# Channel-first x with centred q weights, and separate signals for q's high and low stores

**Profile.** One profiled execution on the slowest core, in us unless ns is written; L12 is line 12 of the kernel. 1 busy time (PEld: TensorE's weight loads), 2 busy tenths in 40 slices (PEclk: granted clock), 3 DMA queues, 4 the chain that ended last, 5 costly groups with the idle time before them and its releaser, 6 DMA issues.

```text
span 795.7 us, 16998 instructions
## 1 busy us (share of the span) xinstructions
PE 754.7 (95%) x5615; PEld 636.0 (80%) x5615; DVE 625.4 (79%) x1379; ACT 562.9 (71%) x781; POOL 181.0 (23%) x185
## 2 busy tenths in 40 slices
PE   6748899999999999999999999999999999999998
PEld 6736779788787979788797978879797888878687
DVE  5737788888888888888888798888888888877453
ACT  4618777777867777786767777776777778676732
POOL 3312032222203222220312222030222222031230
PEclk9769999999999999999999999999999999999999
DMA  8777659394775939486684939667593957639100
GB/s 242 151 113 152 93 154 137 117 146 111 150 120 144 130 122 144 104 162 116 146 120 141 134 109 158 127 134 112 151 147 109 142 120 151 116 106 135 32 28 26
DMA packets 89478, 100.47 MB, mean 126 GB/s; under 512 B 9060, under 2 KB 63576, under 8 KB 89432
## 3 DMA queue, kind: packets, MB, share of 16 engines
q1 hardware_dynamic: 88694, 99.55, 65.0%
q10 hardware_dynamic: 754, 0.53, 0.3%
HBM read 69.22 MB, written 30.83 MB: 126 GB/s over the span
## 4 chain that ended last, share of the span: by engine, by line
PE 54%; DMA 17%; DVE 11%; issue 10%; SPq 4%; ACT 2%; POOL 1%; ACTq 0%; DVEq 0%; POOLq 0%
PE A L866 17%; PE F L866 11%; DMA QR<-qd 7%; PE F L990 4%; PE F L992 4%; PE F L991 4%; PE ST L918 4%; DMA kd<-k_lo 3%; DMA qd<-q_lo 3%; DVE g_lo L594 3%; PE ST L936 3%; PE A L945 3%; DVE xT_hi L638 2%; SPq L247 2%; PE A L961 2%
## 5 line engine op out<-in xcount | busy, mean ns | idle before, releaser
L508 ACT ACTIVATE probs<-ST 78x512 f32<-78x512 f32 x256 | 137.7, 588 | 61.2 <-PE ST L936 57.9
L990 PE MATMUL F<-w_hi,g_hi 128*128 128x256 f32 x480 | 138.5, 289 | 0.0
L594 DVE TENSOR_TENSOR g_lo<-g_f,g_hi 128x512 fp32r<-128x512 f32 x128 | 111.1, 868 | 32.9 <-ACT g_hi L542 30.1
L992 PE MATMUL F<-w_hi,g_lo 128*128 128x256 f32 x480 | 133.9, 279 | 0.0
L991 PE MATMUL F<-w_lo,g_hi 128*128 128x256 f32 x480 | 133.8, 279 | 0.0
L528 ACT ACTIVATE QM<-mask_u 77x2048 fp32r<-77x2048 uint8 x64 | 116.9, 1897 | 0.0
L423 POOL TENSOR_TENSOR xin<-xin,projb 128x1024 f32<-128x1024 f32 x16 | 38.2, 2390 | 317.9 <-DMA xin<-in_x 317.9
L936 PE MATMUL ST<-QM,KM 127*78 127x256 f32 x512 | 93.2, 294 | 5.4 <-ACT probs L508 2.2
L990 PEld LDWEIGHTS F<-w_hi,g_hi 128*128 128x128 f32 x480 | 90.3, 188 | 6.2 <-issue 6.2
L991 PEld LDWEIGHTS F<-w_lo,g_hi 128*128 128x128 f32 x480 | 90.5, 189 | 0.0
L936 PEld LDWEIGHTS ST<-QM,KM 127*78 127x78 f32 x512 | 58.9, 146 | 39.6 <-ACT probs L508 25.9
(11 more groups left out here) (168 smaller groups left out, 1859.4 us busy)
## 6 DMA issues: line engine op xcount, KB each, us to landing
QM<-qd SPq DMA_DIRECT2D x48, 512.0 KB, 14.4
xa<-in_x SPq DMA_DIRECT2D x16, 512.0 KB, 3.9
qd<-q_hi SPq DMA_DIRECT2D x32, 256.0 KB, 2.3
qd<-q_lo SPq DMA_DIRECT2D x32, 256.0 KB, 2.3
xin<-in_x SPq DMA_DIRECT2D x16, 512.0 KB, 5.2
QR<-qd SPq DMA_DIRECT2D x16, 480.0 KB, 5.2
out<-xin SPq DMA_DIRECT2D x30, 256.0 KB, 7.3
KM<-kd SPq DMA_DIRECT2D x48, 156.0 KB, 6.8
```

What stands on the lines that cost most here:

```text
L508: act.activation(probs[:, quad % NSLOT, 2 * (p % 2):2 * (p % 2) + 2], ST[p % 2][0:MX].rearrange("p (h n) -> p h n", n=N), ACT.Exp, scale=S ...
L594: return dve.tensor_tensor(dst, src, hi.bitcast(F32), ALU.subtract)
L990: pe.matmul(dst, g_hi[:, k, tok], w2_hi[:, k], start=(k == 0), stop=False)
L992: last = pe.matmul(dst, g_lo[:, k, tok], w2_hi[:, k], start=False, stop=(k == HC - 1))
```

**Timings so far.**

- time, median of 3 runs: 797.01 us (796.49 to 797.86)
- span of the profiled execution: 795.7 us
- PE (TensorE matmul) busy: 754.7 us, 95%
- DVE (VectorE) busy: 625.4 us, 79%
- ACT (ScalarE) busy: 562.9 us, 71%
- POOL (GpSimd) busy: 181.0 us, 23%
- DMA: 100.47 MB, mean 126 GB/s
- granted TensorE clock, 0 to 53 us: 0.80
- the same, 53 to 100 us: 0.97
- the same, 372 to 417 us: 1.00

**Reference program.**

```python
def layer_norm(x, w, b):
    mu = jnp.mean(x, axis=-1, keepdims=True)
    var = jnp.var(x, axis=-1, keepdims=True)
    return (x - mu) * jax.lax.rsqrt(var + EPS) * w + b
xq = layer_norm(x, qn_w, qn_b)
ctx = layer_norm(context, cn_w, cn_b)
q = (xq @ q_w).reshape(B, N, H, D)
kv = (ctx @ kv_w).reshape(B, M, 2, H, D)
k, v = (kv[:, :, 0], kv[:, :, 1])
attn = jnp.einsum('bnhd,bmhd->bhnm', q, k) * scale
attn = jnp.where(xa_mask[:, None, :, :], neg, attn)
attn = jax.nn.softmax(attn, axis=-1)
out = jnp.einsum('bhnm,bmhd->bnhd', attn, v).reshape(B, N, C)
x = x + out @ proj_w + proj_b
h = layer_norm(x, n2_w, n2_b)
h = jax.nn.gelu(h @ fc1_w + fc1_b, approximate=False) @ fc2_w + fc2_b
return x + h
```

**Change tried.** x is handed over a second time, channel-first per pair (xT). x's mean is no longer subtracted from x: the mean over the input channels is subtracted from q's scaled weights once, at the start. The reciprocal deviation of each token is spread over all partitions by four transposes (scale_rows) and multiplied into xT by VectorE. The token-first x is still loaded, for the statistics, into the memory of o_tok. q's high and low stores signal apart and the low store of the second half is issued behind the gather for the maxima. GpSimd's two bias additions stand elsewhere.

```diff
--- before.py
+++ after.py
@@ memory @@
-        xa = sb("xa", [P, TT, C])
+        xs = sb("xs", [P, KC, TN])
...
         hn = o_tok[:].rearrange("p q n e -> p (q n e)").rearrange("p (t c) -> p t c", c=C)
+        xa = hn
...
-        XT = (A[3], A[1])
+        SCALE_ROWS = A[2]
+        FIRST_SCALE_ROWS = A[3]
+        W_MEAN = (F[0], F[1])
...
-        QM_LOADS, QR_LOADS, K_STORES, Q_STORES = 6 * 16, 6 * 16, 2 * 16, 4 * 16
+        QM_LOADS, QR_LOADS, K_STORES, Q_STORES = 6 * 16, 6 * 16, 2 * 16, 2 * 16
@@ SyncE @@
             def load_xa(j):
...
-                sp.wait_ge(xT_mm, KC * j)
-                sp.dma_start(xa[:], x_rows(j)).then_inc(xa_loaded, 16)
+                sp.wait_ge(stats_done, (TT + NB) * j)
+                sp.wait_ge(hT_mm, least(KC * (j - 2)))
+                sp.dma_start(xa, x_rows(j)).then_inc(xa_loaded, 16)
+
+            def load_xT(j):
...
+                sp.wait_ge(xT_lo_done, KC * j)
+                sp.dma_start(xs[:], xT.rearrange("j (k p) n -> p (j k) n", p=P)[:, bass.ts(j, KC), :]).then_inc(xT_loaded, 16)
...
-            def store_q(j, g):
-                for part, src, done in ((0, q_hi, q_hi_done), (1, q_lo, q_lo_done)):
-                    sp.wait_ge(done, G * j + g + 1)
-                    sp.dma_start(qd[part, g * P:(g + 1) * P], src[:, g].bitcast(F32)).then_inc(q_stored, 16)
+            def store_q_high(j, g):
+                sp.wait_ge(q_hi_done, G * j + g + 1)
+                sp.dma_start(qd[0, g * P:(g + 1) * P], q_hi[:, g].bitcast(F32)).then_inc(q_hi_stored, 16)
+
+            def store_q_low(j, g):
+                sp.wait_ge(q_lo_done, G * j + g + 1)
+                sp.dma_start(qd[1, g * P:(g + 1) * P], q_lo[:, g].bitcast(F32)).then_inc(q_lo_stored, 16)
 
             def gather_q_for_maxima(j):
-                sp.wait_ge(q_stored, Q_STORES * (j + 1))
+                sp.wait_ge(q_hi_stored, Q_STORES * (j + 1))
...
             load_ctx(0)
             load_xa(0)
-            for dst, src in ((raw_kv, kv_w), (raw_q, q_w)):
+            load_xT(0)
+            for dst, src in ((raw_q, q_w), (raw_kv, kv_w)):
...
                 if prep:
                     store_k(j + 1)
-                    store_q(j + 1, 0)
+                    store_q_high(j + 1, 0)
+                    store_q_low(j + 1, 0)
                     gather_k_for_maxima(sp, j + 1)
-                    store_q(j + 1, 1)
+                    store_q_high(j + 1, 1)
                     gather_q_for_maxima(j + 1)
+                    store_q_low(j + 1, 1)
                     gather_k_for_scores(sp, j + 1)
                     gather_q_for_scores(j + 1)
+                if ahead:
+                    load_xT(j + 2)
@@ GpSimd @@
             def add_proj_b(j, par):
                 pool.wait_ge(xin_loaded, 16 * (j + 1))
+                pool.wait_ge(g_lo_done, HC * j)
...
             def body(j, par, mlp, prep, ahead):
                 add_proj_b(j, par)
-                if mlp:
-                    add_fc2_b(j - 1, 1 - par)
                 low_o(j, 0)
                 low_o(j, 1)
                 if ahead:
                     rstd_x(j + 2)
                 rstd_h(j, 0)
                 rstd_h(j, 1)
+                add_fc2_b(j, par)
             pairs_of(pool, body)
-            add_fc2_b(PAIRS - 1, 1)
@@ ScalarE @@
-            for hi, raw, nw in ((kvw_hi, raw_kv, 2), (qw_hi, raw_q, 0)):
-                for k in range(KC):
-                    act.activation(hi[:, k], raw[:, k], ACT.Copy, scale=vecs[:, nw, k:k + 1]).then_inc(w_hi_done, 1)
+            for k in range(KC):
+                act.activation(w_q[:, k], raw_q[:, k], ACT.Copy, scale=vecs[:, 0, k:k + 1]).then_inc(w_q_done, 1)
+            for k in range(KC):
+                act.activation(kvw_hi[:, k], raw_kv[:, k], ACT.Copy, scale=vecs[:, 2, k:k + 1]).then_inc(w_hi_done, 1)
+            for k in range(KC):
+                act.wait_ge(w_centred, k + 1)
+                act.activation(qw_hi[:, k], w_q[:, k], ACT.Copy).then_inc(w_hi_done, 1)
@@ VectorE @@
-            def normalise_x(j):
-                dve.wait_ge(rstd_step, 2 * (j + 1))
-                for t in range(TT):
-                    dve.tensor_scalar(xa[:, t], xa[:, t], moms[:, t, 0:1], rstd[:, t:t + 1],
-                                      ALU.subtract, ALU.mult).then_inc(xn_done, 1)
+            def scale_x(j, rows):
+                dve.wait_ge(rows_mm, j + 1)
+                dve.wait_ge(xT_loaded, 16 * (j + 1))
+                for k in range(KC):
+                    dve.tensor_tensor(xs[:, k], rows[:], xs[:, k], ALU.mult).then_inc(xs_done, 1)
...
-            def xT_split(j, k):
-                n = KC * j + KC - k
-                dve.wait_ge(xT_mm, n)
-                dve.tensor_copy(xT_hi[:, k], XT[k][:]).then_inc(xT_hi_done, 1)
-                dve.wait_ge(xT_hi_done, n)
-                low(xT_lo[:, k], XT[k][:], xT_hi[:, k]).then_inc(xT_lo_done, 1)
+            def xT_split(j):
+                dve.wait_ge(xs_done, KC * (j + 1))
+                dve.wait_ge(f1_mm, least(HC * (j - 1)))
+                for k in range(KC):
+                    dve.tensor_copy(xT_hi[:, k], xs[:, k]).then_inc(xT_hi_done, 1)
+                for k in range(KC):
+                    dve.wait_ge(xT_hi_done, KC * j + k + 1)
+                    low(xT_lo[:, k], xs[:, k], xT_hi[:, k]).then_inc(xT_lo_done, 1)
...
             normalise_ctx(0)
-            normalise_x(0)
+            scale_x(0, FIRST_SCALE_ROWS)
+            for k in range(KC):
+                dve.wait_ge(w_mean_mm, 1)
+                dve.tensor_tensor(w_q[:, k], w_q[:, k], W_MEAN[0][:, 0:C], ALU.subtract).then_inc(w_centred, 1)
...
-                g_low(j, 2)
+                for k in range(2, HC - 4):
+                    g_low(j, k)
                 if ahead:
-                    normalise_x(j + 2)
-                for k in range(3, HC - 2):
+                    scale_x(j + 2, SCALE_ROWS)
+                for k in range(HC - 4, HC - 2):
                     g_low(j, k)
@@ TensorE @@
-            def xT(j, k):
-                pe.wait_ge(xn_done, TT * (j + 1))
+            def scale_rows(j, bank):
+
+                pe.wait_ge(rstd_step, 2 * (j + 1))
                 for t in range(TT):
-                    last = pe.transpose(XT[k][:, t * P:(t + 1) * P], xa[:, t, k * P:(k + 1) * P], ident[:])
-                last.then_inc(xT_mm, 1)
+                    last = pe.transpose(bank[:, t * P:(t + 1) * P], rstd[:, t:t + 1].to_broadcast([P, P]), ident[:])
+                last.then_inc(rows_mm, 1)
...
+            scale_rows(0, FIRST_SCALE_ROWS)
+            pe.wait_ge(w_q_done, KC)
+            for k in range(KC):
+                last = pe.matmul(W_MEAN[0][:, 0:C], average[:, 0], w_q[:, k], start=(k == 0), stop=(k == KC - 1))
+            last.then_inc(w_mean_mm, 1)
+            cT(0)
...
                 if prep:
+                    pe.wait_ge(xs_done, KC * (j + 2))
                     cT(j + 1)
                     pe.wait_ge(shiftT_done, j + 1)
-                    xT(j + 1, 1)
-                    pe.wait_ge(gelu_done, least(HC * j - 1))
-                    xT(j + 1, 0)
...
                 if prep:
+                    pe.wait_ge(gelu_done, least(HC * j - 1))
                     q_proj(j + 1, 0)
...
+                    if ahead and k == 4:
+                        pe.wait_ge(v_done, j + 2)
+                        scale_rows(j + 2, SCALE_ROWS)
```

More of the change, by code:

```diff
@@ L7, with xattn_block @@
 from contextlib import ExitStack
-def xattn_block(nc, x, ctx, maskT, qn_w, qn_b, cn_w, cn_b, n2_w, n2_b, q_w, kv_w, proj_w, proj_b,
+def xattn_block(nc, x, xT, ctx, maskT, qn_w, qn_b, cn_w, cn_b, n2_w, n2_b, q_w, kv_w, proj_w, proj_b,
                 fc1_w, fc1_b, fc2_w, fc2_b, out):
@@ L110, in xattn_block @@
             raw_q, raw_kv, raw_p = raw("raw_q", KC, C), raw("raw_kv", KC, 2 * C), raw("raw_p", G, C)
+            w_q = raw("w_q", KC, C)
+            average = raw("average", 1, P)
             pat_m, pat_r = raw("pat_m", 1, MX), raw("pat_r", 1, MX)
@@ L163, in xattn_block @@
         rstd_step = sem("rstd_step")
-        xn_done = sem("xn_done")
+        xT_loaded = sem("xT_loaded")
+        rows_mm = sem("rows_mm")
+        xs_done = sem("xs_done")
+        w_q_done = sem("w_q_done")
+        w_mean_mm = sem("w_mean_mm")
+        w_centred = sem("w_centred")
         cn_done = sem("cn_done")
@@ L170, in xattn_block @@
         cT_lo_done = sem("cT_lo_done")
-        xT_mm = sem("xT_mm")
         xT_hi_done = sem("xT_hi_done")
@@ L180, in xattn_block @@
         k_stored = sem("k_stored")
-        q_stored = sem("q_stored")
+        q_hi_stored = sem("q_hi_stored")
+        q_lo_stored = sem("q_lo_stored")
         v_mm = sem("v_mm")
@@ L274, in load_xa @@
                     sp.wait_ge(consts, CONSTS)
-                sp.wait_ge(xT_mm, KC * j)
-                sp.dma_start(xa[:], x_rows(j)).then_inc(xa_loaded, 16)
+                sp.wait_ge(stats_done, (TT + NB) * j)
+                sp.wait_ge(hT_mm, least(KC * (j - 2)))
```

(60 more changed lines are left out.)

**Outcome.** The kernel now needs 6.8% more time.

| | before | after |
|---|---|---|
| time, median of 4 runs each | 796.75 us (795.87 to 797.86) | 851.68 us (850.75 to 853.94) |
| ratio, 95% interval | | 1.068 (1.066 to 1.071) |
| span of the profiled execution | 795.7 us | 849.5 us |
| PE busy | 754.7 us, 95% | 765.8 us, 90% |
| DVE busy | 625.4 us, 79% | 590.2 us, 69% |

A forecast was written before the change was run, and what follows sets the result against it. The prediction took TensorE to bound the kernel away from the ramp, so savings there count in full. Sum: 797.0 - 6.7 - 5 + 2 = 787.3 us; forecast 787 us, 8 times in 10 between 779 and 795.

The forecast's parts named there:

- the separate signal saves only about 0.4 us of issue: At q's stores before the gather for the maxima: high store issued ahead of low, so signalling apart saves about 0.4 us.
- strongest way to end slower: New 512 KB loads and GpSimd's add beside VectorE's work hold up each pair 1 us: about 802 us; chance slower 0.08.
- The second term: TensorE's wait for q's gather ahead of the maxima, 6.5 us in ten waits: 5 us of it counted as saved.
- The first term: Ahead of the scores, eight transposes of x dropped, four of scale rows added: 0.42 us less per pair, 6.7 us altogether.
- The third term: At the start, xT needed before the weights and one more round for q's weights: guessed 2 us more.

**Why the prediction was wrong.**

The main cause: the low store of q's second half, moved behind the gather for the maxima, lands too late for ScalarE's write of the attention output. That output (high part oT_hi, low part oT_lo) lies over q's memory, and ScalarE waits for q's high and low stores before it writes. In the changed kernel ScalarE waited 61.9 us for this store, and TensorE 40.4 us for oT_lo; a pair lasts 49.14 us and not 45.89. With the store put back ahead of the gather alone, the kernel took 797.95 us in place of 851.68. With the store left late, the output's low part moved to other memory and ScalarE's wait for the low store dropped, it took 798.27 us. With the late store alone in the kernel before, it took 869.7 us, against 799.44 us. All three agree.

The loss has two parts in the traces. Against the kernel with the store put back, TensorE's idle time grew from 45.7 to 83.7 us, and its busy time from 751.4 to 765.8 us for the same 5,555 instructions, at a mean granted clock of 0.960 and not 0.976. The clock accounts for that second part in size, by an estimate from these numbers: (1 - 0.960) x 849.5 less (1 - 0.976) x 797.1 is 15 us. So about 14 of the 52 us between the two spans are the same work at a lower clock, and the rest is waiting.

- **The step that failed: "the separate signal saves only about 0.4 us of issue".** The prediction looked at the gather alone, as the one reader that waits for the stores. The diff moves the low store to the other side of the gather, and three waits still ask for it: SyncE's ahead of the gather for the scores, ScalarE's before it writes the next q, and ScalarE's before it writes the attention output. The prediction's sum had no term for any of them, and the last one cost the time. The profile before showed how little room there was: the low store landed at 391.64 and the output's write started at 391.71. A wait of 61.9 / 15 = 4.1 us in a pair came of it. The forecast was 787 us, with a range of 779 to 795 us. Its strongest way to end slower, about 802 us, was new loads and GpSimd's moved add; the kernel with channel-first x and those additions, but the old order and waits of the stores, took 799.77 us (ratio 0.9992, 0.9958 to 1.0026), so these did not do it.
- **The second term: 5 of the 6.5 us that TensorE waits for q's gather were to come back.** That wait did go: 0.5 us is left in the changed kernel, 1.1 us with the store put back, and 3.4 us where the gather waits for the low stores too. The subtraction for the low part of an MLP activation (g_lo), which took 2.62 us beside GpSimd's adds, is 0.69 us once these are moved, and the mean of all 128 fell from 868 to 690 ns. The Trainium skill, page SBUF — State Buffer, section Who interferes with whom, says that a VectorE instruction with two SBUF inputs contends with a GpSimd one that reads SBUF. The trace agrees: the slow g_lo started at 380.46, within GpSimd's adds of 377.98 to 382.71. No run moved these additions alone. The time did not fall with this wait, since other waits grew, as the next step shows.
- **The first term: eight transposes of x dropped and four of the scale rows added, 16 x 0.42 = 6.7 us less.** Wrong even without the store. The eight stood at the head of a body, where the first exponential waits for ScalarE's table load and not for TensorE; it starts 2.31 us after the context's transposes with them and without them. What TensorE saved it waited: its waits ahead of the scores, for the transfer of the maxima and for ScalarE's exponentials, are 4.1 us before and 13.0 us with the store put back. The four new ones stand in the first MLP product, where TensorE has no gap. On top of the kernel with the store put back, four more at the head left a steady pair at 45.77 us and the time within noise (ratio up by 0.0014); four more in the product made the pair 46.20 us and moved the ratio by 0.0060 (4.8 us, 0.34 us for each of 14 groups). So the change took 0.84 us per pair where it was free and added about 0.4 us where it was not. On the table load the Trainium skill, page ScalarE: Activation LUTs, section What ACT_TABLE_LOAD costs, has about 1283 ns and a drain of about 1380 ns beside it. The trace has 1.28 us for the load; it starts within 0.03 us of the end of the activation ahead of it, and the first exponential starts 0.12 us after its end, so no such drain shows here.
- **The third term: the start, 2 us more.** About right: the context's transposes of the first body stand at 56.03 us before, at 58.53 us in the changed kernel, and at 58.92 us with the store put back. A new wait of TensorE for q's scaled weights is 3.2 us in the changed kernel. The granted clock up to 53 us was also lower, 0.69 and not 0.80, and what each of the two adds is not shown.
- **Where the expected 10 us went, then.** With the store put back, the spans differ by +1.4 us from before: +2.9 us up to the first body, +0.95 over its first two pairs, -1.5 over the next twelve, and -0.96 to the end. In one steady pair the transposes of the MLP's normalised input start 0.69 us sooner after the head (30.73 and 31.42 us), which fits q and its gather coming sooner, and the pair ends only 0.24 us sooner (45.79 and 46.03 us), since the scale rows take about 0.4 us in between. Over twelve pairs the gain is 0.12 us each.

**What to carry to other kernels.**

When a transfer is moved behind another in a queue, list all who wait for its end, the buffers that are reused above all, and read from the timeline how much room each has; the reader that the change is made for is only one of them. Before a saving on the busiest engine is counted, look at what ends the next wait at that place: time taken from it in the shadow of another engine's work gives nothing back, and the same instructions put elsewhere can cost in full.

**What the runs showed of the hardware.**

- A 256 KB store to DRAM lands in 2.1 us (median of 16) when it is issued ahead of the gather and in 5.4 us when it is issued behind it. In the pair shown it took 5.23 us, issued 0.8 us after the first part of a gather of 480 + 96 KB on the same queue. The Trainium skill, page DMA: Bandwidth & Descriptors, section Queues, rings and completion order, says that each DMA engine takes up the descriptors of a ring in their order; this agrees, but no run issued the store from another queue.
- A transfer's landing can slip by 3.3 us at no cost where no wait on it ends late: with the output's low part over other memory and ScalarE's wait for the low store dropped, these stores took 5.4 us (median) and the time was that of the kernel with stores of 2.1 us (798.27 and 797.95 us).
- After some of its waits TensorE also ran slower. In the changed kernel it was busy 3.71 of the 6 us from 126 to 132 us, with a wait for oT_lo between, and from 132 to 138 us the mean granted clock was 0.72, so part of that stretch ran at the lower level, 1.2 GHz. With the store put back it was busy throughout 120 to 140 us, at a granted clock of 1.00. Not every such wait did this: after the one of 2.22 us that ended at 378.64 us the granted clock stayed 1.00 up to 400 us.
